# Projections made block by block inside the large product, two batches ahead

**Trace summary.** One profiled execution on the slowest core, in us unless ns is written; L12 is line 12 of the kernel. 1 busy time (PEld: TensorE's weight loads), 2 busy tenths in 40 slices (PEclk: granted clock), 3 DMA queues, 4 the chain that ended last, 5 costly groups with the idle time before them and its releaser, 6 DMA issues.

```text
span 1186.8 us, 20966 instructions
## 1 busy us (share of the span) xinstructions
PE 1177.9 (99%) x6253; PEld 1007.2 (85%) x6254; DVE 943.1 (79%) x929; ACT 884.8 (75%) x1793; POOL 614.6 (52%) x1178
## 2 busy tenths in 40 slices
PE   8999999999999999999999999999999999999998
PEld 5788888888888888888888888888888888888887
DVE  7878777887788788878887887788788878877887
ACT  7777777777777777777777777777777777777773
POOL 1554555455555555554555555455545544554554
PEclk9999999999999999999999999999999999999999
DMA  7433333445443444434454434433333333333311
GB/s 284 156 131 113 120 132 113 124 132 151 124 124 124 142 124 124 147 118 124 130 150 128 121 124 144 124 106 127 121 106 107 135 112 106 118 130 106 107 71 72
DMA packets 43510, 149.77 MB, mean 126 GB/s; under 512 B 5722, under 2 KB 7131, under 8 KB 43484
## 3 DMA queue, kind: packets, MB, share of 16 engines
q1 hardware_dynamic: 40136, 141.12, 34.4%
q0 software_dynamic: 2304, 8.39, 4.5%
q10 hardware_dynamic: 1044, 0.01, 0.0%
HBM read 74.00 MB, written 75.50 MB: 126 GB/s over the span
## 4 chain that ended last, share of the span: by engine, by line
PE 98%; DMA 1%; DVE 1%; ACT 0%; issue 0%; POOL 0%; DVEq 0%; POOLq 0%
PE big_ps L386 77%; PE h_ps L354 19%; PE big_ps L398 0%; DMA w_rows<-w_max_dram 0%; PE idle_ps L419 0%; PE h_ps L425 0%; PE big_ps L412 0%; DVE h L490 0%; ACT hw L300 0%; ACT hi L285 0%; PE idle_ps L398 0%; POOL hw L698 0%; DMA w_max_dram<-w_max_turn 0%; DMA ys<-in_fside_8xS 0%; DVE scaled L469 0%
## 5 line engine op out<-in xcount | busy, mean ns | idle before, releaser
L386 PE MATMUL big_ps<-signT,hi 128*128 128x512 f32 x2032 | 639.7, 395 | 2.1 <-DVE scaled L469 2.1
L386 PE MATMUL big_ps<-signT,lo 128*128 128x512 f32 x2032 | 628.8, 390 | 0.0
L300 ACT ACTIVATE hw<-h,lnw_t 128x128 f32<-128x128 f32 x1016 | 311.8, 390 | 266.3 <-DVE h L490 266.3
L723 POOL TENSOR_TENSOR rstd_side<-var_side,neg_half 32x4 f32<-32x4 f32 x128 | 276.0, 2156 | 409.7 <-DVE var_side L526 409.7
L386 PEld LDWEIGHTS big_ps<-signT,lo 128*128 128x128 f32 x2032 | 381.5, 188 | 81.2
L386 PEld LDWEIGHTS big_ps<-signT,hi 128*128 128x128 f32 x2032 | 372.4, 188 | 73.7 <-issue 2.2
L490 DVE TENSOR_TENSOR h<-h_ps,bias_dev 128x1024 f32<-128x1024 f32 x128 | 156.7, 1224 | 223.5 <-PE h_ps L354 223.5
L354 PEld LDWEIGHTS h_ps<-subj_w,xc 128*128 128x128 f32 x2048 | 248.4, 192 | 10.3 <-issue 0.6
L354 PE MATMUL h_ps<-subj_w,xc 128*128 x2048 | 249.2, 275 | 0.0
L729 POOL COPY rstd<-rstd_side 32x1 f32<-32x1 f32 x512 | 199.0, 389 | 23.8
L713 POOL COPY sq_side<-sq_turn 32x32 f32<-32x32 f32 x512 | 121.0, 236 | 116.4 <-DVE sq_turn L516 100.6
(11 more groups left out here) (55 smaller groups left out, 338.1 us busy)
## 6 DMA issues: line engine op xcount, KB each, us to landing
out<-ys SPq DMA_DIRECT2D x127, 512.0 KB, 2.9
first_xs<-in_x SPq DMA_DIRECT2D x64, 512.0 KB, 4.0
w_rows<-in_x SPq DMA_DIRECT2D x64, 512.0 KB, 4.1
out<-out_shift POOLq DMA_DIRECT2D x16, 512.0 KB, 5.3
w_rows<-in_L_ffn_weight SPq DMA_DIRECT2D x8, 512.0 KB, 9.0
subj_w<-in_L_cond_weights SPq DMA_DIRECT2D x1, 512.0 KB, 8.0
out_gain<-in_L_ffn_gamma SPq DMA_DIRECT2D x1, 512.0 KB, 12.2
w_rows<-in_L_ffn_ln_bias SPq DMA_DIRECT2D x1, 512.0 KB, 15.3
```

What stands on the lines that cost most here:

```text
L300: last = nc.scalar.activation(hw[:, par, k * P:(k + 1) * P], h[:, par, k * P:(k + 1) * P], ACT.Copy, scale=lnw_t[:, k:k + 1])
L386: return nc.tensor.matmul(big_ps[:, par, o:o + HALF], part[:, par, k * P:(k + 1) * P], signT[:, k, o:o + HALF], start=(k == 0 and part is hi),
L723: nc.gpsimd.tensor_tensor(rstd_side[:], var_side[:], neg_half[0:Q, :].broadcast_to([Q, NQ]), ALU.pow).then_inc(rstd_side_done, 1)
```

**Old kernel.**

- time before, median of 3: 1187.04 us (1186.96 to 1187.26)
- the profiled execution's own time: 1188.61 us
- its span: 1186.8 us
- busy in that span: TensorE: 1177.9 us (99%)
- TensorE's weight loads: 1007.2 us (85%)
- VectorE: 943.1 us (79%)
- ScalarE: 884.8 us (75%)
- GpSimd: 614.6 us (52%)
- granted TensorE clock: 1.0

**Task.**

```python
def _L0_cond_ref(x, subjects, weights, bias):
    w = weights[subjects]
    b = bias[subjects]
    out = jnp.einsum('bct,bcd->bdt', x, w)
    return out + b[:, :, None]

def _L0_ffn_ref(x, weight, gamma, beta, ln_weight, ln_bias):
    mean = jnp.mean(x, axis=-1, keepdims=True)
    var = jnp.mean(jnp.square(x - mean), axis=-1, keepdims=True)
    xn = (x - mean) * jax.lax.rsqrt(var + 1e-5) * ln_weight + ln_bias
    out = jnp.einsum('bsk,ok->bso', xn, jnp.sign(weight))
    return out * jnp.max(jnp.abs(weight)) * gamma + beta

x = x + _L0_ffn_ref(_L0_cond_ref(x, subject, cond_w, bias), weight, gamma, beta, ln_w, ln_b)
```

**Modification.** The first product that does it is that of batch 4, and the last that of batch 125. In such a product the eight blocks of the projection of batch i + 2 are issued in the second half (k from 4 to 7), one behind each pair of large steps. The projection's waits, for `xc` of that batch and for `h` of the batch before it, stand at the middle of the product. An extra projection (batch 5) is made ahead of the loop, and the product of batch 126 has none.

```diff
+            def product_around_projection(b, par):
+
+                s = pe.value_load(subj_id[0:1, bass.ds(b + 2, 1)], min_val=0, max_val=S - 1)
+                pe.wait_ge(hi_done, b + 1)
+                pe.wait_ge(lo_done, b + 1)
+                pe.wait_ge(big_read, b - 1)
+                for k in range(K):
+                    if k == K // 2:
+                        pe.wait_ge(centred, b + 3)
+                        pe.wait_ge(h_done, b + 2)
+                    for n, part in enumerate((hi, lo)):
+                        for o in (0, HALF):
+                            last = product_step(par, k, part, o)
+                        if k >= K // 2:
+                            j = 2 * (k - K // 2) + n
+                            proj = nc.tensor.matmul(h_ps[:, j * P:(j + 1) * P], xc[:, par, j * P:(j + 1) * P],
+                                                    subj_w[:, bass.ds(s, 1), :].rearrange("c a d -> c (a d)"),
+                                                    start=True, stop=True)
+                last.then_inc(big_done, 1)
+                proj.then_inc(projected, 1)
...
-            def window(i, u, steady):
-                project(i + 1, (u + 1) % 2)
-                large_product(i, u % 2, steady)
-
             for i in range(1, PE_UNROLL):
-                window(i, i, i >= 2)
+                project(i + 1, (i + 1) % 2)
+                large_product(i, i % 2, i >= 2)
+            project(PE_UNROLL + 1, 1)
             with pe.Fori(1, B // PE_UNROLL - 1) as g:
                 for u in range(PE_UNROLL):
-                    window(PE_UNROLL * g + u, u, True)
+                    product_around_projection(PE_UNROLL * g + u, u % 2)
             for u in range(PE_UNROLL):
                 i = B - PE_UNROLL + u
-                if i + 1 < B:
-                    project(i + 1, (u + 1) % 2)
-                if i + 1 < B:
+                if i + 2 < B:
+                    product_around_projection(i, u % 2)
+                elif i + 1 < B:
                     large_product(i, u % 2, True)
```

**Forecast.** TensorE was taken to bound the kernel, a batch being 1.78 us of projection and 7.29 us of large steps. Winning two thirds of 5.6 us (0.046 us in each of 122 batches) gave 1183 us, range 1172 to 1206.

**Effect.** The edit cost 0.61% of the run time.

| | before | after |
|---|---|---|
| time, median (4 runs each) | 1187.07 us (1186.96 to 1187.26) | 1194.89 us (1193.78 to 1194.92) |
| ratio after to before | | 1.0061, 95% interval 1.0049 to 1.0074 |
| span of the profiled execution | 1186.8 us | 1193.1 us |
| TensorE busy | 1177.9 us | 1185.2 us |
| VectorE, ScalarE busy | 943.1, 884.8 us | 943.3, 884.9 us |

The change costs 7.8 us. The two spans differ by less, 6.3 us, because the profiled execution of the kernel before was itself 1.5 us over the median (1188.61 us). TensorE's busy time grew by 7.3 us and no other engine's did by more than GpSimd's 2.1 us. First the page of the changed kernel, its costliest groups: count, busy us, mean ns of one, and idle time before.

What follows compares the result with a forecast made beforehand.

Steps and rivals of the forecast that it cites:

- the restart: Large product's first ten steps behind the projection: 0.046 us late a batch, 5.6 us over 122 batches, two thirds expected won.
- The strongest way to slower: At the eight returns to large steps: 0.014 us each, less 0.046 us a batch; 8 us, 1195 us; slower 0.35.
- The waits in mid-product: Middle of the large product: inputs centred before it starts, h taken in its first 2 us, so no new stall.
- The chances: Whole kernel: faster by over 0.2%, 0.42; within 0.2%, 0.23; slower, 0.35.

**Why the prediction was wrong.**

The main cause of the measured outcome: when the large product is interrupted by a step of another length, the steps of 512 columns behind the interruption are slow, 225 to 236 ns (mostly 230 and more) against a settled 226.7, for seven or ten steps where as many follow, in some cases for three. Before the change the product was interrupted once a batch, by the projection of the next batch as a whole, and its 32 steps took 37 ns more than 32 settled ones (7290.0 ns against 7253.3). The change interrupts it eight times, seven of them followed by two large steps only, and of these fourteen steps one alone is settled: the 32 large steps take 7372.5 ns, 82.5 ns more. The projection's sixteen passes (two for each block) became 22.5 ns shorter. The rest, 60.0 ns in each of 122 batches, is 7.3 us of the measured 7.8 (1187.07 to 1194.89 us). In six other kernels, with the small work placed otherwise, the same working by single steps comes within 0.4 us of the measured difference.

Point by point:

- *TensorE bounds the kernel, and only the distance of its own steps counts.* Right. The large product's idle time for other engines fell from 2.1 to 0.8 us, and the kernel still became slower.
- *A batch is 1.78 us of projection and 7.29 us of large steps.* Right: 1783.3 and 7290.0 ns by single loads. The settled step was put at 0.226 us and is 226.7 ns, so the restart, the slow start of the large product behind the projection, had 37 ns to give, not 46. Its slow steps are the first seven, not ten.
- *What can be won is the restart, and two thirds of it will be.* This is the step that failed. I took the restart for something that happens once, behind a long series of short passes, and would mostly vanish behind a single block. The runs showed the opposite. With one block alone in the middle of the product and the other seven at its end, ten steps were slow behind the one block, and the kernel cost 6.1 us more than the kernel before. With the blocks in two runs of four, the restart behind the middle run was that of the whole projection step for step (seven slow steps), and the cost was 4.0 us. Three runs of blocks with at least eight large steps behind each took 1195.28 us, 7.8 us over, as much as the change's eight single blocks. Four runs of two blocks with four large steps between them cost 2.4 us. Nor was the old restart won: the 18 large steps behind the eighth block begin with the same seven slow ones and lose 38 ns.
- *One pass of 0.11 us seems to cover the load behind it, so no large gap at the returns from a block to the large product.* Right as to the gap: the passes ahead of a return take 110.8 to 111.7 ns in both kernels. With float32 passes of 0.43 us in the projection's place, which cover the load completely, the slow steps were still there (up to 235.8 ns), so an uncovered load isn't what makes them slow.
- *The strongest way to slower: each return costs 0.014 us, 1195 us.* The total came out there by luck, from errors that cancelled. The first large step behind the whole projection was read as 0.24 us from starts of two digits and is 235.8 ns, 9 over a settled one and not 14; behind the seven new returns the first step loses 7 ns in the mean. I left the second step out, which loses 4.6; the seven returns cost 12 ns each over two steps (82.5 divided by 7). I took 46 ns of the old restart off, which weren't won, and the shorter passes, which I didn't price, gave 22.5 ns back.
- *The waits in mid-product are met, no new stall.* Right, by the same idle time of 0.8 us.
- *The chances.* The one fact that spoke for a gain was that the restart happened once a batch. The same rows held the fact against it: ten steps that I had read as 46 ns late together behind one return, which is a rate for what any further return might do. Priced at that rate, the two steps behind each new return (2 times 4.6 ns, times 7) come to 65 ns a batch, which should have been the likeliest case, and the gain its rival.

What makes the steps slow stays open. Out as the cause are, each by a run:

- work two batches ahead: with four runs of two blocks the kernel kept it and took 1189.5 us, and the kernel before has slow steps without it;
- a load that isn't covered by the pass before it: with passes of 0.43 us the slow steps remained;
- a change of kind between float32 and float32r: a single step of 128 columns in the product's own float32r with the product's own weights was followed by steps of 233.3 and 230.0 ns;
- VectorE's read of the projection from `h_ps`, and the semaphore waits: with two runs of four blocks the series recurs in mid-product, with neither beside it.

In every run the interrupting step wrote another PSUM tile than the large product does. In the last product of the kernel before, sixteen steps of 256 columns into `big_ps` are followed by sixteen into another tile, and all but the first two of the steps are 120 ns apart, so a change of the output tile alone doesn't do it there. The length of the slow stretch isn't set by the interruption alone: behind the same sixteen passes of a whole projection seven steps were slow in the kernel before, and three in the run that added four short steps to the middle of the product. The durations recur within 1 ns in every batch of the steady part of a run, and the series of ten ends in the same five values as the series of seven (230.0, 235.8, 228.3, 232.5, 231.7). That looks like a steady order that two streams of TensorE fall into after some steps; this is argued, and no run here shows which streams.

**What to carry to other kernels.**

A series of equal matmuls that runs without waits has a settled pace, and each interruption by a step of another length (0.11 and 0.43 us here, among steps of 0.23) may cost several steps before it is back: date single steps by the starts of the weight loads, and count how many are slow behind one interruption, before you put small work between large. If small matmuls must go in and there is no wait that they would fill, keep them in one series: of the six orders tried here with the same work, that was the fastest. Where a first step after a switch is dearer, price all steps behind it up to the next switch, not the first alone.

**What the runs showed of the hardware that was not expected.**

- The cost of interrupting the large product doesn't grow steadily with the number of interruptions: against one a batch, two cost 4.0 us (four blocks each) or 6.1 (one and seven), three 7.8, four 2.4 and eight 7.8.
- A settled large step in float32r takes 226.7 ns. The Trainium skill, "TensorE: Matmul & The Clock Gate", section "Back-to-back issue gap", gives N / 2.4 + 2.5 ns for an isolated gap between matmuls of N columns, some 216 ns for 512. In the start of the kernel before, bfloat16 matmuls of 512 columns are indeed 216 ns apart by their loads; the float32r steps aren't, at the same granted clock of 1.0, so for them the measured 226.7 decides.
- A bfloat16 weight load among float32r steps came late. In the run with short extra steps it started 462 ns after the load before it, the time of the two large steps ahead of it, and 0.27 us after that load had ended. So one bfloat16 step of 128 columns with its load cost 134 ns (587.4 ns from the load ahead to the one behind, less two settled steps), against 108 ns for a float32r step of the same width.
- Two float32 products of 512 columns took 1714 ns a batch where eight of 128, with as many columns in all, took 1783 ns. A pass of 512 columns takes 428.4 ns, which is 107.1 for each 128 of its columns; a pass of 128 columns in a series takes 111.7. So nearly all of the short pass's time is that of its columns, and no run shows what the other 4.6 ns are.
